# Constant rows of the padded keys written once by DMA, 24-row copies and moves, and more first-layer keys moved by DMA

**Profile.** The page is one execution under the profiler, slowest core; times in us unless marked ns, Lnnn a source line. Parts: engine busy times, 40 slices in busy tenths (PEclk is TensorE's granted clock), DMA queues, the critical chain, the costliest instruction groups (busy, mean ns, idle before and its releaser), DMA issues.

```text
span 182.8 us, 4053 instructions; the slowest of 8 cores (179.5 to 182.8 us)
## 1 busy us (share of the span) xinstructions
PE 169.3 (93%) x1260; PEld 128.9 (71%) x1260; DVE 114.8 (63%) x356; ACT 118.7 (65%) x257; POOL 45.4 (25%) x87
## 2 busy tenths in 40 slices
PE   7669869999999999898999899999999999999992
PEld 3358638958677667585567687897786889689751
DVE  7319756627998795636559678899392895006133
ACT  7993998795546708778177423892894829594921
POOL 5200000475973211420107503900000000004011
PEclk9969995559999999999999999999999999999998
DMA  6870008994000000000469349100000000000001
GB/s 162 204 267 4 2 7 242 135 379 167 0 5 2 0 0 4 0 4 15 104 90 145 84 25 170 42 0 0 4 2 4 0 0 4 0 0 4 0 5 57
DMA packets 6420, 10.68 MB, mean 58 GB/s; under 512 B 744, under 2 KB 4344, under 8 KB 6144
## 3 DMA queue, kind: packets, MB, share of 16 engines
q1 hardware_dynamic: 6256, 10.29, 24.1%
q10 hardware_dynamic: 144, 0.13, 0.2%
HBM read 9.20 MB, written 0.29 MB: 52 GB/s over the span
## 4 chain that ended last, share of the span: by engine, by line
PE 78%; ACT 11%; DVE 5%; issue 3%; POOL 1%; ACTq 0%; DVEq 0%
PE bank L758 15%; PE bank L742 15%; PE bank L776 13%; PE bank L835 8%; PE bank L826 5%; PE bank L818 4%; ACT k_heads L897 4%; PE bank L694 4%; ACT k_heads L890 3%; PE warm_ps L687 3%; PE bank L785 2%; DVE row_max L1123 2%; PE bank L750 2%; PE bank L704 2%; PE bank L723 1%
## 5 line engine op out<-in xcount | busy, mean ns | idle before, releaser
L920 ACT ACTIVATE probs<-bank 128x512 f32<-128x512 f32 (+1 forms) x112 | 55.5, 575 | 16.2 <-PE bank L758 11.9
L1123 DVE TENSOR_REDUCE row_max<-bank 128x1 f32<-128x512 f32 x64 | 40.2, 683 | 23.7 <-PE bank L742 23.4
L742 PE MATMUL bank<-k_heads,q_rows 128*128 128x512 f32 (+3 forms) x128 | 45.3, 425 | 2.2 <-ACT q_rows L874 1.7
L758 PE MATMUL bank<-q_maxed,k_heads 128*128 128x256 f32 x224 | 44.6, 314 | 0.0
L758 PEld LDWEIGHTS bank<-q_maxed,k_heads 128*128 128x128 f32 x224 | 35.4, 198 | 7.6 <-issue 4.9
L1120 DVE CUSTOM_DVE_ANT_0 bank<-bank,in_second_s 128x256 f32<-128x256 f32 (+1 forms) x64 | 29.6, 519 | 7.1 <-PE bank L742 7.1
L742 PEld LDWEIGHTS bank<-k_heads,q_rows 128*128 128x128 f32 x128 | 23.6, 210 | 6.4 <-issue 2.9
L776 PE MATMUL bank<-probs,v_ext 128*32 128x256 f32 (+1 forms) x448 | 25.8, 373 | 0.9 <-POOL probs L1207 0.8
L1198 POOL CAST max_part<-row_max 128x8 fp32r<-128x8 f32 x16 | 3.2, 198 | 91.0 <-DVE row_max L1123 54.3
L1215 POOL TENSOR_TENSOR spread<-xnT,spread 128x256 f32<-128x256 f32 (+1 forms) x24 | 21.3, 917 | 7.4 <-DMA spread<-expert_rows 7.4
L776 PEld LDWEIGHTS bank<-probs,v_ext 128*32 128x32 f32 x448 | 14.2, 111 | 10.4 <-POOL probs L1207 1.8
(11 more groups left out here) (122 smaller groups left out, 191.0 us busy)
## 6 DMA issues: line engine op xcount, KB each, us to landing
spread<-expert_rows SPq DMA_DIRECT2D x8, 256.0 KB, 6.1
in_w_s<-in_w SPq DMA_DIRECT2D x2, 1024.0 KB, 12.2
spread<-expert_rows SPq DMA_DIRECT2D x16, 128.0 KB, 6.4
in_second_s<-in_second SPq DMA_DIRECT2D x1, 645.5 KB, 10.0
in_rope_s<-in_rope SPq DMA_DIRECT2D x1, 512.0 KB, 6.9
in_expert_s<-in_expert SPq DMA_DIRECT2D x1, 512.0 KB, 10.9
k_heads<-k_rows SPq DMA_DIRECT2D x4, 128.0 KB, 2.7
k_heads<-k_rows SPq DMA_DIRECT2D x4, 96.0 KB, 2.8
```

The costliest lines, as they stand in the source:

```text
L742: mm = pe.matmul(bank[:, c:c + n], q_rows[:, g, P * qb:P * qb + P], k_heads[:, g, m, 0:n], start=True, stop=True)
L758: mm = pe.matmul(bank[:, c:c + queries(t, q0)], k_heads[:, g, m, P * kb:P * kb + P], q_maxed[:, g, q0:HCOLS * (t + 1)], start=True, stop=True)
L920: nc.scalar.activation(probs_of(l, g, t)[:, i, m, 0:n], W.bank(step)[:, 0:n], ACT.Exp, scale=1.0 / SQRT_DK)\
L1123: ins = dve.tensor_reduce(most, scores, AX.X, ALU.max)
```

**Timings so far.**

| what | before |
|---|---|
| median of 3 runs | 184.17 us (184.0 to 184.44) |
| the profiled execution, its own time | 184.57 us |
| span of the profiled execution, slowest core | 182.8 us (cores: 179.5 to 182.8) |
| TensorE matmul busy | 169.3 us (93%), 1260 instructions |
| of it filler products, L687 | 17.3 us, 76 instructions |
| VectorE busy | 114.8 us (63%) |
| ScalarE busy | 118.7 us (65%) |
| GpSimd busy | 45.4 us (25%) |
| chain that ended last | TensorE 78%, ScalarE 11%, VectorE 5% |
| mean granted TensorE clock of the cores | 0.948 to 0.976 |

**Computes.**

```python
# layer 0, layer 1
scores = einsum('bhqd,bhkd->bhqk', Q, K) / sqrt(8)      # layer 0: causal, layer 1: + slopes * (key - query)
attn = softmax(scores); ctx = einsum('bhqk,bhkd->bhqd', attn, V); s = ctx @ Wo.T (+ bo)
# ffn of layer 0: x + x @ expert_w[argmax(x @ gate_w.T)].T
# ffn of layer 1: sum over the top 2 of 8 experts of share * relu(x @ W1[e]) @ W2[e]
x = x + s * silu(g)
```

**Modification.**

- The rows of each member are laid out anew: key terms in rows 0 to 23, the two maximum rows at 24, the two slope rows at 26. The four fixed rows (-1 and the positions) are loaded from a small input, converted once, and written by four DMAs into `k_heads` after the zeroing; both layers use them.
- The copies of the keys lose their bias and touch 24 rows a member. The third `sel` product of layer 1 (`places`) goes, and so do its 512-column load and its cast.
- In layer 0 only half 0 of groups 0 and 1 is written straight to `k_heads`; all else goes to `k_rows` in one copy of 128 rows and is moved by four DMAs for each half.
- For experts 0 to 3 of layer 1's first half, the gate row is broadcast by a product on TensorE and multiplied on VectorE (`near`) in place of a DMA broadcast and a GpSimd product.
- The scheduler's ranks, its filler gap (0.482 to 0.291), the banks that each use may hold, and a term for the longest path below a step are new, so each engine's order changes.

```diff
-MAX_ROW, SLOPE_ROW, TERM_ROW = 0, 2, 8
+
+TERM_ROW, MAX_ROW, SLOPE_ROW = 0, 24, 26
+FIXED_ROWS = 4
 TERMS = (("hi", "hi"), ("hi", "lo"), ("lo", "hi"))
...
 def placed_at_once(l, n, g, t):
 
-    return n == "k" and (l == 0 or (g, t) == (0, 1))
+    return n == "k" and ((t == 0 and g < 2) if l == 0 else (g, t) == (0, 1))
+
+
+def moved_groups(l, t):
+    return [g for g in range(GROUPS) if not placed_at_once(l, "k", g, t)]
+
+
+def spread_near(l, t, e):
+
+    return (l, t) == (1, 0) and e < NEAR
 
 
...
-            if l == 1:
-                add(("kz", 1, t), b + piece + RANK["kz"],
-                    [(("sel", 1, "k", g, t), sel_reader("k", g)) for g in range(GROUPS) if not placed_at_once(1, "k", g, t)]
-                    + [(("st", 0, g, 1, i, m), PE) for g in range(GROUPS) for i in range(len(T_PARTS[0][1])) for m in range(MEMBERS)],
-                    (SP, 0.7 * MEMBERS), (QUEUE, 2.3))
+            moved = moved_groups(l, t)
+            read = [(("st", 0, g, 1, i, m), PE) for g in moved for i in range(len(T_PARTS[0][1])) for m in range(MEMBERS)] if l else \
+                   [(("zero", 0, g, i), ACT_E) for g in moved for i in range(2)]
+            add(("kz", l, t), b + piece + RANK["kz"][l], [(("sel", l, "k", g, t), ACT_E) for g in moved] + read,
+                (SP, 0.7 * MEMBERS), (QUEUE, 2.3))
...
-WARM_GAP = 0.482
+WARM_GAP = 0.291
...
-MOST = {"S": 3, "T": 3, "W": 4, "O": 3, "Y": 2}
+MOST = {"S": 2, "T": 3, "W": 4, "O": 4, "Y": 2}
...
-                if kind == "kz":
+                if kind == "fixed":
+                    sp.wait_ge(fixed_cast, 1)
+                    sp.wait_ge(*heads_zeroed.at(last_of(ACT_E, [("zero", 0, g, i) for g in range(GROUPS) for i in range(2)])))
+                    for m in range(MEMBERS):
+                        rows = slice(ROWS * m + MAX_ROW, ROWS * m + MAX_ROW + FIXED_ROWS)
+                        sp.dma_start(k_heads[rows, :, m, :].bitcast(F32), fixed_r[:].bitcast(F32).unsqueeze(1).to_broadcast([FIXED_ROWS, GROUPS, SEQ]))\
+                          .then_inc(fixed_in, 16)
+                elif kind == "kz":
                     t = step[2]
-                    c = piece_cols(1, t)
-                    moved = [g for g in range(GROUPS) if not placed_at_once(1, "k", g, t)]
-                    sp.wait_ge(*W.emptied(last_of(ACT_E, [("sel", 1, "k", g, t) for g in moved])))
-                    for g in moved:
-                        sp.wait_ge(*W.filled(last_of(PE, [("st", 0, g, 1, i, m) for i in range(len(T_PARTS[0][1])) for m in range(MEMBERS)])))
+                    c, moved = cols_of(t), moved_groups(l, t)
+                    sp.wait_ge(*W.emptied(last_of(ACT_E, [("sel", l, "k", g, t) for g in moved])))
+                    if l == 0:
+                        sp.wait_ge(*heads_zeroed.at(last_of(ACT_E, [("zero", 0, g, i) for g in moved for i in range(2)])))
+                    else:
+                        for g in moved:
+                            sp.wait_ge(*W.filled(last_of(PE, [("st", 0, g, 1, i, m) for i in range(len(T_PARTS[0][1])) for m in range(MEMBERS)])))
                     for m in range(MEMBERS):
-                        rows = slice(ROWS * m, ROWS * m + ROWS)
-                        sp.dma_start(k_heads[rows, moved[0]:, m, c].bitcast(F32), k_rows[rows, moved[0]:, c].bitcast(F32)).then_inc(k_moved[t], 16)
+                        rows = slice(ROWS * m, ROWS * m + MAX_ROW)
+                        sp.dma_start(k_heads[rows, moved[0]:, m, c].bitcast(F32), k_rows[rows, moved[0]:, c].bitcast(F32)).then_inc(k_moved[l][t], 16)
                 else:
                     t, e = step[2:]
                     c = piece_cols(l, t)
...
-                    placed = l == 1 and n == "k"
-                    mm = pe.matmul(bank[:, c], pick[rows, PICK[n, "lo"], :], part[n, "lo"][rows, c], start=False, stop=not placed)
-                    if placed:
-                        pe.wait_ge(*slope_step.at(("slopes", 1)))
-                        mm = pe.matmul(bank[:, c], pick[rows, PICK["place"], :], places[rows, c], start=False, stop=True)
+                    mm = pe.matmul(bank[:, c], pick[rows, PICK[n, "lo"], :], part[n, "lo"][rows, c], start=False, stop=True)
...
+                    if step == steps_of(PE, ("s",))[0]:
+                        pe.wait_ge(fixed_in, 16 * MEMBERS)
                     pe.wait_ge(*W.emptied(("sel", l, "q", g, t)))
                     for piece in key_pieces(l, t):
                         if placed_at_once(l, "k", g, piece):
                             pe.wait_ge(*W.emptied(("sel", l, "k", g, piece)))
                         else:
-                            pe.wait_ge(k_moved[piece], 16 * MEMBERS)
+                            pe.wait_ge(k_moved[l][piece], 16 * MEMBERS)
                     W.take(pe, step)
...
+                elif kind == "near":
+                    t, e = step[2:]
+                    pe.wait_ge(*W.emptied(("ohT", l, t)))
+                    W.take(pe, step)
+                    pe.matmul(bank[:, 0:HCOLS], ident[0:E, e:e + 1].to_broadcast([E, P]), ohT[l][:, cols_of(t)], start=True, stop=True)\
+                      .then_inc(full, 1)
...
-                    pe.wait_ge(*xe_done.at(("xe", 1, t, e)))
+                    pe.wait_ge(*(W.emptied(("near", 1, t, e)) if spread_near(l, t, e) else xe_done.at(("xe", 1, t, e))))
...
-                            ins = nc.scalar.activation(k_rows[:, g, c], W.bank(step)[:, c], ACT.Identity, bias=col["minus_rows"])
+                            if l == 1:
+                                act.wait_ge(k_moved[0][t], 16 * MEMBERS)
+                            ins = nc.scalar.copy(k_rows[:, g, c], W.bank(step)[:, c])
                         else:
                             if l == 0:
                                 act.wait_ge(*heads_zeroed.at(last_of(ACT_E, [("zero", 0, g, i) for i in range(2)])))
                             else:
                                 act.wait_ge(*W.filled(last_of(PE, [("st", 0, g, 1, i, m) for i in range(len(T_PARTS[0][1])) for m in range(MEMBERS)])))
                             for m in range(MEMBERS):
-                                rows = slice(ROWS * m, ROWS * m + ROWS)
-                                ins = nc.scalar.activation(k_heads[rows, g, m, c], W.bank(step)[rows, c], ACT.Identity,
-                                                           bias=col["minus_rows"][rows])
+                                rows = slice(ROWS * m, ROWS * m + MAX_ROW)
+                                ins = nc.scalar.copy(k_heads[rows, g, m, c], W.bank(step)[rows, c])
                     ins.then_inc(W.free_sem(step), 1)
                 elif kind == "zero":
                     g, i = step[2:]
...
+                elif kind == "near":
+                    t, e = step[2:]
+                    c = cols_of(t)
+                    dve.wait_ge(*W.emptied(("xnT", l, t)))
+                    dve.wait_ge(*y0_step.at(("y0", 0, e)))
+                    dve.wait_ge(*W.filled(step))
+                    dve.tensor_tensor(spread[e][:, c], xnT[l][:, c], W.bank(step)[:, 0:HCOLS], ALU.mult).then_inc(W.free_sem(step), 1)
...
+    ins["fixed"] = np.full((FIXED_ROWS, SEQ), -1.0, np.float32)
+    ins["fixed"][SLOPE_ROW - MAX_ROW:] = np.arange(SEQ) - (SEQ - 1)
```

More of the change, by code:

```diff
@@ L39 @@
 PROBS = 2
+NEAR = 4
 S_PARTS = ([[[(1, 0), (0, 256)]], [[(3, 0)], [(2, 0)]]], [[[(HALF * t + n, 0)] for n in range(HALF)] for t in HALVES])
@@ L108 @@
 SWITCH, RELOAD, DRAIN = 0.1, 0.105, 0.17
-LOADED = {"x0": 3.9, "x1": 4.2, "qk": 5.2, "rope": 7.9, "rows": 9.0, "gatev": 10.3, "second": 12.0, "places": 13.0,
+LOADED = {"x0": 3.9, "x1": 4.2, "qk": 5.2, "rope": 7.9, "rows": 9.0, "gatev": 10.3, "second": 12.0,
           "expert0": 14.0, "w1": 45.0, "w2": 50.0}
+ACT_FROM = 2.7
 XE_FROM = 0.475
@@ L114 @@
 SHARE_OP = 12
-WARM_GAP = 0.482
+WARM_GAP = 0.291
 WARM_COLUMNS = 384
 WARM_FROM, WARM_PRODUCT, COLD_PRODUCT = 1.2, 0.163, 0.3
-SLACK = {PE: 0.0, ACT_E: 0.15, DVE: 0.0, POOL: 0.18, SP: 0.0}
+SLACK = {PE: 0.012, ACT_E: 0.0, DVE: 0.0, POOL: 0.166, SP: 0.0}
 STICK = 0.0
 RANK = {
[5 rows of a table removed]
-    "y1": (0.83, 19.88), "hid": -17.31, "slopes": 80.33, "gating": (-86.82, 71.35), "tail": (42.12, 133.44),
-    "reader": (-64.97, 4.7), "piece": 46.18, "kz": 76.48, "later": 5.75, "zero": 78.69, "ones": (-148.68, 149.79),
[5 rows of a table added]
+    "hid": 44.48, "slopes": -6.56, "gating": (-125.05, 112.6), "tail": (108.26, 265.01),
+    "reader": (-75.76, 110.09), "piece": 20.91, "kz": (49.89, 134.55), "fixed": -118.35, "path": 55.89,
+    "near": 28.26, "near_each": 7.71, "later": -41.95, "zero": 74.04, "ones": (-208.5, 180.2),
 }
@@ L140, in add @@
             needs = [(step, engine)]
-    add(("slopes", 1), RANK["slopes"], ["rows", "places", (("s", 0, 0, 0, 0), DVE)], (DVE, 1.6))
+    add(("slopes", 1), RANK["slopes"], ["rows", (("s", 0, 0, 0, 0), DVE)], (DVE, 1.15))
     for g in range(GROUPS):
         for i in range(2):
```

(83 more changed lines are left out.)

19 lines of the change are left out of this document (7 added, 12 removed), and 10 rows, old and new, of the table RANK.

**Outcome.** The edit saved 4.7% of the run time.

The changed kernel takes 175.68 us (median of 4 runs, 174.83 to 175.75) against 184.15 us before: ratio 0.953, 95% interval 0.950 to 0.956, so 8.5 us faster. The profiled execution took 174.83 us; its slowest core spans 172.9 us.

A forecast was written before the change was run, and what follows sets the result against it. ScalarE was taken to bound layer 0's start, with TensorE busy nearly always from 40 us. Start copies, clock and turn summed as 184.2 - 2.5 - 0.5 - 0.7 = 180.5 us, range 177.3 to 184.5.

The forecast's parts named there:

- That the gain lies at the start and at the turn, and nowhere else: Whole kernel: TensorE is busy nearly always from 40 us; other engines count only at layer 0's start and between layers.
- The start, counted as 2.5 us from the ScalarE copies and 0.5 us from the clock: Layer 0's start: fewer ScalarE key copies ahead of TensorE's wait until 27.56 us save 2.5 us; shorter low clock, 0.5 us.
- The clock as a chance of 0.5 us: Behind the start's idle stretch, 10 us at clock 0.50 may get shorter if TensorE idles less: 0.5 us.
- The turn, counted as 0.7 us: Between the layers: shorter `sel` and near experts without DMA or GpSimd give perhaps 0.7 us, partly offset on TensorE and VectorE.
- That the new order might lose elsewhere: Part of the slower case: the new order loses time elsewhere, for 186 us with the delayed moves; slower had chance 0.16.
- The rival: a key move that waits behind broadcasts, 186 us: Layer 0's SyncE queue: a 2.7 us move may take 6 or more, delaying second-half scores; 186 us, slower had chance 0.16.

**Why the prediction missed: both gains were there, both sized too small.**

The forecast was 180.5 us, with 177.3 us as the lowest of its range, and the changed kernel took 175.68 us. It counted 3.0 us for the start of layer 0 and 0.7 us for the turn between the layers; they were worth 4.4 us and 3.9 us.

**That the gain lies at the start and at the turn, and nowhere else.** This held. TensorE was busy to 93% before and 94% after. Layer 0 ends 3.3 us earlier on the slowest core, and the part from the second layer's first scores to the end fell from 86.3 to 78.5 us, because work that stood in it was done at the turn.

**The start, counted as 2.5 us from the ScalarE copies and 0.5 us from the clock.** The mechanism was right and the term too small. The changed kernel without its near experts, with the order of its start kept, took 179.60 us, against 183.97 us for the kernel before: all that the change does apart from the near experts is worth 4.4 us. I had counted only the copies ahead of one TensorE wait at 27.56 us. But in the kernel before ScalarE was busy 1.9 of every 2 us from 22 us to 28 us and 1.4 to 1.9 us of them up to 40 us, so copies taken off behind that wait counted too: layer 0's expert products begin at 34.2 us in place of 39.4 us. ScalarE was also freed of more than the 8.4 us that I had counted in layer 0: 32 copies of 466 ns became 8 of 364 ns and 6 of 381 ns, 9.7 us less, since every copy is 0.1 us shorter without its bias.

With all first-layer keys written by ScalarE again and every engine's order left alone, the changed kernel took 182.40 us in place of 175.68 us: 6.7 us. So the order of the change needs the light copies. But 6.7 us is not their share of the gain. The kernel before has the same copies, each longer, in an order made for them, and it reached the last step of layer 0 at 87.7 us, against 92.3 us in that kernel.

**The clock as a chance of 0.5 us.** Its sign was right. Ten more filler products in the idle stretch of the kernel before gave 1.2 us (182.91 us against 184.07 us). Two cores of the one profiled execution of before show its price too: at mean clocks of 0.949 and 0.976 they span 182.8 and 179.5 us, 3.3 us apart. By mean clock times span, the slower one had 18.6 us at half clock (2 x 0.051 x 182.8) and the faster one 8.6 us, so 10.0 us at half clock went with 3.3 us. The Trainium skill, "TensorE: Matmul & The Clock Gate", section Terms, reckons the penalty as the throttled time times one minus the clock's share; as an estimate from that page this is 5.0 us. The measured 3.3 us decide. On the slower core ScalarE was busy 1.4 to 1.9 of every 2 us from 28 to 40 us, at half clock, so it may have set part of the pace; that this is the reason is not shown. How the 4.4 us of the start, and the 6.7 us of the kernel with the heavy copies, divide between ScalarE's time and the half clock stays open: fillers put into the first two idle stretches of the latter only put the half clock off (182.52 us).

**The turn, counted as 0.7 us.** This is the step that failed in its reasoning, and by the larger factor: it was worth 3.9 us. I took the near experts for a shorter path, "which need neither DMA nor GpSimd", with a price on TensorE and VectorE, and I had seen that part of the turn's busy time was filler. The price exists: with no near expert but the same start, layer 0 comes to its last step 1.4 us earlier on the slowest core and 2.6 us earlier by the median of the cores. But the gain is another one. The near experts make 16 products of 0.43 us, 6.9 us of real work, ready while TensorE has only fillers to run. Without them the kernel took 179.60 us, 3.9 us more, and ran 7.2 us of fillers from 80 to 100 us against 1.15 us. From the second layer's first scores to the end, the three kernels with near experts (the changed one, and the two with all first-layer keys written by ScalarE) take 78.3 to 78.5 us on their slowest cores; the five without them take 84.6 to 86.3 us. The step to take was to ask what ready work could stand in place of the 5.7 us of fillers that the kernel before ran in those 20 us.

**That the new order might lose elsewhere.** It did not, and it gave little alone: a new order found by the same scheduler, on the work of before, took 183.52 us, 0.5 us under the kernel before (184.07 us beside it). Another search might find a better one.

**The rival: a key move that waits behind broadcasts, 186 us.** It did not come about, as the change issues the second half's move behind one broadcast only. TensorE did idle 1.65 us of the 2 us from 38 to 40 us on the slowest core, but by the profile it waited there for GpSimd's product with a broadcast, not for a key move. An order that issued that move behind all eight broadcasts left TensorE idle for 7.20 us on the DMA of the keys, and that kernel, also without near experts, took 186.92 us.

The 8.5 us have two main causes of like size. Lighter key copies on ScalarE in layer 0's start, with an order that uses them, gave 4.4 us (183.97 to 179.60 us), and 16 expert products that run in the turn in place of fillers gave 3.9 us (179.60 to 175.68 us); the sum is 8.3 us, as the kernel before took 183.97 us in the one comparison and 184.15 us in the other. Within the first part the copies and the order were not told apart: a new order alone gave 0.5 us on the old work, and the changed kernel lost 6.7 us with the copies put back. The shorter key selection of the second layer is in this part too and was not measured by itself.

**What to carry to other kernels.**

When an engine is busy almost without a gap for many microseconds and others follow it, price work taken from it over the whole of that stretch, not up to the first wait that shows its name. When a part of a change is taken out with the order kept, the loss can be larger than what the part gave, as the order was made for it; put the kernel before beside it. Where filler products keep TensorE's clock up, list their time as room: a change that makes real work ready by then is worth a good part of that time (here 6.9 us of products gave 3.9 us), even if the new path costs other engines something. A move by DMA is as good as its place in the queue: issue it ahead of the bulk transfers.

**What the runs showed of the hardware.**

A ScalarE copy from PSUM of 256 columns hardly gets shorter with fewer partitions: 24 partitions took 364 ns and 128 took 381 ns. What shortened it was leaving out the bias: with a bias column, 32 partitions took 466 ns and 128 took 475 ns. The Trainium skill, "ScalarE: Activation LUTs", section What ACT_TABLE_LOAD costs, says that each pointer operand of 128 x 1 adds about 93 ns; the traces agree, with 94 to 102 ns. So the 24 rows of the change's copies save little time by themselves.

On some cores the granted clock fell after an idle stretch of TensorE, and filling that stretch put the fall off to the next: on the slowest core of the kernel before, TensorE was busy 0.44 of the 2 us from 26 to 28 us and the clock was then 0.50; with that filled, on the slowest core of that run, it was busy 1.12 of 2 us from 32 to 34 us and the clock was 0.50 from 34 us on. But the same idle stretch did not bring the fall on every core. Core 1 and then core 3 of the one profiled execution of before:

```profile
26.00:28.00 2.00, 0.44 (x2) 0.44 (x3) 0.00 (x0) 1.93 (x6) 0.00 (x0) 0.91 0.09 30
28.00:30.00 2.00, 2.00 (x12) 1.82 (x11) 1.73 (x10) 1.67 (x4) 0.00 (x0) 0.50 0.90 250
```

```profile
26.00:28.00 2.00, 0.55 (x5) 0.55 (x5) 0.06 (x1) 1.93 (x6) 0.00 (x0) 1.00 0.11 39
28.00:30.00 2.00, 1.86 (x16) 1.54 (x15) 2.00 (x12) 1.94 (x5) 0.00 (x0) 1.00 0.75 228
```

Core 3 kept the full clock up to 34 us, with TensorE busy only 1.12 of the 2 us from 30 to 32 us, and had half clock for part of the 4 us from 34 to 38 us.
